# Graph attention on one core: who makes the addition's one-hots

## The edit

The one-hots of the addition were made on ACT: 14 instructions for |local - column| and one for relu(1 - that) over the whole block. Now DVE makes them, by one comparison (column == local) for each tile, in the order between product(i, 3) and weigh(i - 1). DVE first waits until the addition of block i-2, which read the same buffer, is done. The semaphore dist_got is gone.

```diff
@@ vector
+            def one_hots(i):
+                wait(dve, agg_done, i - 1)
+                for t in range(B):
+                    last = nc.vector.tensor_scalar(onehot[i % 2][:, t, :], iota_row[:, :], local[:, i, t:t + 1], None,
+                                                   ALU.is_equal)
+                last.then_inc(hot_got, 1)
...
                 if i < BLOCKS:
                     product(i, 2)
                     product(i, 3)
+                    one_hots(i)
                 if i > 0:
                     weigh(i - 1)
@@ scalar
-            def one_hots(i):
-                v = i % 2
-                for t in range(B):
-                    last = nc.scalar.activation(onehot[v][:, t, :], iota_row[:, :], ACT.Abs,
-                                                bias=local[:, i, t:t + 1], scale=-1.0)
-                last.then_inc(dist_got, 1)
-                act.wait_ge(dist_got, i + 1)
-                nc.scalar.activation(onehot[v][:, :, :], onehot[v][:, :, :], ACT.Relu, bias=one[:, 0:1],
-                                     scale=-1.0).then_inc(hot_got, 1)
...
-                if i < BLOCKS:
-                    one_hots(i)
```

More of the change, by code:

```diff
@@ L752, in attend @@
         wide_got, oT_got, qe_put, prod_got = sem("wide_got"), sem("oT_got"), sem("qe_put"), sem("prod_got")
-        dist_got, hot_got, starts_got = sem("dist_got"), sem("hot_got"), sem("starts_got")
+        hot_got, starts_got = sem("hot_got"), sem("starts_got")
         score_got, fwd_got, run_got = sem("score_got"), sem("fwd_got"), sem("run_got")
```

## What the kernel has to compute

```python
h = relu(layernorm(x))
q, k, v = h @ Wq + bq, h @ Wk + bk, h @ Wv + bv      # 8 heads of 32; q is scaled
s = einsum('edh,edh->eh', q[dst], k[src])
e = exp(s - segment_max(s, dst)[dst])
attn = e / segment_sum(e, dst)[dst]
x = x + segment_sum(attn[:, None, :] * v[src], dst).reshape(n, -1) @ Wo + bo
h = relu(layernorm(x))
msg = einsum('nf,rfo->rno', h, weight)[rel, src] * norm * sigmoid(gate[rel, src])
x = x + relu(segment_sum(msg, dst))
```

## Baseline

| what | value |
|---|---|
| median of 3 runs | 5850.01 us |
| lowest and highest | 5848.11, 5855.75 us |
| the profiled execution, its own time | 5859.47 us |
| its span | 5857.9 us |
| its mean granted PE clock | 0.857 |

### One profiled run, no edit

How to read it: one execution, slowest core, us unless ns; L and a number is a source line. 1 busy time by engine, 2 the same in 40 slices (tenths; PEclk the granted TensorE clock), 3 DMA queues, 4 the chain that set the end, 5 groups by cost and what they waited for, 6 DMA issues and landing times. The chain is left out here.

```text
span 5857.9 us, 61145 instructions
## 1 busy us (share of the span) xinstructions
PE 4329.1 (74%) x18733; PEld 3409.1 (58%) x18733; DVE 3264.8 (56%) x6715; ACT 2231.9 (38%) x4597; POOL 3204.0 (55%) x3356
## 2 busy tenths in 40 slices
PE   7788888888888888799999999645554554554554
PEld 5566666666666666588888888534443443443443
DVE  7688888888989888645545454322222222222222
ACT  5556655556555555455555555200000000000000
POOL 0377777777777777300000000377777777777776
PEclk9899999999989989899999999877777777777777
DMA  7777877777878777454454544444444444444443
GB/s 228 257 242 243 247 241 243 242 243 242 244 241 245 239 239 242 156 194 194 193 196 189 197 192 192 157 121 119 119 119 120 119 119 121 119 119 121 119 119 107
DMA packets 412716, 1083.33 MB, mean 185 GB/s; under 512 B 75045, under 2 KB 192862, under 8 KB 387300
## 3 DMA queue, kind: packets, MB, share of 16 engines
q0 software_dynamic: 214352, 659.52, 38.2%
q1 hardware_dynamic: 198036, 419.88, 19.8%
HBM read 789.97 MB, written 289.13 MB: 184 GB/s over the span
## 5 line engine op out<-in xcount | busy, mean ns | idle before, releaser
L1480 POOL DMA_INDIRECT msg_in<-msg_rows,msg_idx x1666 | 1590.6, 955 | 1848.8 <-POOLq L1071 1341.1
L810 POOL DMA_INDIRECT kvg<-kv_rows,src_idx x1666 | 1603.1, 962 | 674.2 <-issue 503.2
L1542 PE MATMUL sum_ps_c<-msg_in,hot 128*128 128x256 f32 x3332 | 1013.4, 477 | 1051.7 <-DMA msg_in<-msg_rows,msg_idx 1051.7
L1542 PEld LDWEIGHTS sum_ps_c<-msg_in,hot 128*128 128x128 f32 x3332 | 811.7, 248 | 1253.5 <-issue 1096.1
L1008 PE MATMUL sum_ps<-kvg,onehot 128*128 128x264 f32 x3332 | 930.9, 446 | 193.7 <-DVE kvg L893 193.7
L1008 PEld LDWEIGHTS sum_ps<-kvg,onehot 128*128 128x128 f32 x3332 | 734.8, 224 | 366.4 <-issue 215.3
L1498 DVE SCALAR_TENSOR_TENSOR result<-sums_c,x_in 128x256 f32<-128x256 f32 x119 | 50.8, 427 | 1600.0 <-ACT sums_c L1530 1600.0
L1530 ACT COPY sums_c<-sum_ps_c 128x256 f32<-128x256 f32 x119 | 44.3, 372 | 2072.7 <-PE sum_ps_c L1548 2037.4
L1376 PE MATMUL big_ps<-w_hi,h_hi 128*128 128x512 f32 x1568 | 665.2, 424 | 0.0
L998 PE MATMUL qe_ps<-q_win,onehotT 128*128 128x256 f32 x3332 | 520.5, 296 | 192.1 <-DVE kvg L833 188.7
L1376 PE MATMUL big_ps<-w_hi,h_lo 128*128 128x512 f32 x1568 | 622.3, 397 | 0.0
(11 more groups left out here) (197 smaller groups left out, 4671.3 us busy)
## 6 DMA issues: line engine op xcount, KB each, us to landing
msg_rows<-msg SPq DMA_DIRECT2D x196, 1024.0 KB, 3.9
local_wide<-local_rows SPq DMA_DIRECT2D x119, 448.0 KB, 5.2
kvg<-kv_rows,src_idx POOLq DMA_INDIRECT x1666, 4.0
msg_in<-msg_rows,msg_idx POOLq DMA_INDIRECT x1666, 2.8
kv_rows<-kv_two SPq DMA_DIRECT2D x48, 512.0 KB, 3.0
agg_rows<-sums SPq DMA_DIRECT2D x119, 132.0 KB, 3.3
hT_win<-hT_rows SPq DMA_DIRECT2D x119, 128.0 KB, 4.9
x_in<-x_rows SPq DMA_DIRECT2D x119, 128.0 KB, 2.3
```

The lines of the kernel that those rows point to most:

```text
L810: pool.indirect_dma_start(out=kv[u][:, t, 0:2 * D], out_offset=None, in_=kv_rows, in_offset=bass.IndirectOffsetOnAxis(ap=src_idx[:, i, t:t ...
L1480: pool.indirect_dma_start(out=msg[u][:, t, :], out_offset=None, in_=msg_rows, in_offset=bass.IndirectOffsetOnAxis(ap=msg_idx[:, i, t:t + 1 ...
L1542: last = nc.tensor.matmul(sum_ps[u][:, :], hot[u][:, t, :], msg[u][:, t, :], start=t == 0, stop=t == B - 1 and isinstance(i, int) and i == 0)
```

## Measured

The edit cost 7.5% of the run time.

| | before | after |
|---|---|---|
| median | 5851.96 us (8 runs) | 6291.74 us (8 runs) |
| lowest to highest | 5847.17 to 5855.75 us | 6286.21 to 6296.82 us |
| span of the profiled execution | 5857.9 us | 6289.1 us |
| its mean granted PE clock | 0.857 | 0.825 |

The ratio is 1.0752, with a 95% interval of 1.074 to 1.0763: 440 us slower. First the page of the kernel after: busy time and share of the span by engine, and the slices of DVE, ACT and the granted clock.

What follows compares the result with a forecast made beforehand. The prediction took VectorE (DVE) to bound attention. It added 357 us for the comparisons and 95 us for PE's clock to 5850, giving 6302 us; it predicted 6300 us, range 6180 to 6430.

Steps and rivals of the forecast that it cites:

- the slow form: In attention, an addition's 28 matmuls on PE taking 9.22 us, not 6.47, with the granted clock at 0.50 (1.2 GHz).
- step 3: PE's clock in attention: about 3 us more idle per block, more slow additions, 0.8 us more DVE wait per block, 95 us.
- The way to no slowdown: Comparisons at about 1.7 us, absorbed by waits before L859 and the exponents: about 5850 us; chances 0.01 faster, 0.02 within 0.2%.

## Looking back

### Why the prediction was right

The forecast was 6300 us, and 6292 us were measured: moving the one-hots (the 0/1 matrices with which TensorE adds edges into nodes) from ScalarE (ACT) to VectorE (DVE) made the kernel 440 us slower. The main cause is DVE's own time. The 14 comparisons lengthen its work by 2.91 us in each of the 119 blocks, 346 us, at a place where DVE never waits, just ahead of the weighing. The other 94 us are a longer wait of DVE for TensorE, whose addition now runs partly at 1.2 GHz in every block read.

1. "ACT's 15 instructions release nobody late, so taking them away saves nothing." Right. With these one-hots left out on both engines from the third block on the kernel took 5850.6 us, as before (5851.0 beside it). With ACT doing its old share and DVE the comparisons as well, it took 6294.4 us, as with the change.

2. "The comparisons cost their length in full, 3.0 us a block, 357 us." Right in kind and nearly in size. The weighing had no idle time before it, neither before nor after, and the addition, the border scan and the next weighing hang on it. DVE's time in a block without its waits rose from 16.45 to 19.36 us, 2.91 us or 346 us in all. The price came from an instruction of the same kind and length on one partition, which began 0.19 us ahead of its successor. 14 comparisons on 128 partitions needed 2.83 us up to the weighing in the block shown, 0.202 each, and 2.86 in the mean. The form with two operands, 0.262 each, would have given 3.67 us, too much. A control bears it out: with two more matmuls a block on TensorE in the kernel before and five more in the kernel with the change, DVE waited 149 us in attention in both, and the two were 327 us apart.

3. "TensorE idles about 3 us longer ahead of the addition, more blocks see the slow form, and DVE waits 0.8 us more per block, 95 us." The size was right, 0.79 us, 94 us, but partly by luck: 0.8 was picked between nothing and 1.6 us and not worked out. TensorE's idle time there went from 1.61 to about 4.4 us. The additions took 6.47 us in 41 of 107 blocks read before and 7.85 to 9.53 in the others; now they take 7.85 to 9.52 in all 107 read, and the border scan waits in 118 blocks, not in 73, about 1.9 us each time. Work put on TensorE in that idle time showed that the slow additions are a cost of their own: with five more matmuls a block the kernel with the change took 6121.6 us, 170 less. Two more in the kernel before took off 57 us.

4. The picture behind step 3 was too simple, though. With nine more matmuls TensorE no longer idled ahead of the addition, and the clock fell all the same, behind 1.5 us of idle time earlier in the block. The nine took up the slow stretch in place of the addition, which then needed 6.39 us in 108 of 110 blocks read. So the filled idle time does not keep the clock up in each block; it gives the clock time to come back before the work on which DVE waits. Nor does the clock need a long idle stretch to fall: with the comparisons moved to another place TensorE idled at most 0.75 us at a time in the block read, the clock fell to 0.50 behind 0.72 and 0.63 us of it, and 102 of 108 additions took 8.51 to 8.55 us. Why it falls in one block and not in the next, in the kernel before and with five matmuls more in the kernel after, stays open.

5. "The way to no slowdown is that comparisons at half the price vanish in DVE's waits." They had neither the price nor the place. Moved ahead of the border scan, where DVE waits, they took off 178 us (6113.9 us), but not by running in the wait: they write the buffer that the running addition reads, and waited for it 1.3 us a block. The gain was that DVE waited for the addition's end only, and no longer for the transposes behind it and once more after the scan: 159 us in all and not 310.

The Trainium skill, "TensorE: Matmul & The Clock Gate", section "What's actually happening", says that throttled is the default state and that activity releases it. The runs agree as far as they go: the granted clock came back to 1.00 while TensorE was at work, in the change's kernel within the addition, in the filled one within the added matmuls.

The Trainium skill, "VectorE: DVE Perf Modes", section on the TRN2 errata, gives VectorE 58 + FD/Accel cycles at 0.96 GHz for an instruction with operands in SBUF, where FD is the number of elements and Accel the multiplier of the performance mode; its tier table puts tensor_scalar on f32 at 2x. By that a comparison of 128 elements would be an estimated (58 + 64) / 0.96 = 127 ns; the trace has 202 from start to start, and that counts. With an Accel of 1 the estimate would be 194 ns and lie close, but that is no proof of one element a cycle: another tensor_scalar of this kernel, f32 with one per-partition operand, took 1121 ns for 119x1792, where 1792 cycles of 0.96 GHz alone would be an estimated 1867 ns.

### What to carry to other kernels

Before work is moved off a half-idle engine, look at the engine that takes it, at the very place. Here that engine set the pace and had 0.0 us of idle time ahead of the next instruction, and the moved work was paid in full, with a quarter on top (440 us for 346). Before work is moved within that engine's order toward a wait, see whether the wait is also the one for the buffer that the work writes. And when a producer is slowed, look at the consumer's clock: here TensorE idled 4.4 us ahead of its addition in place of 1.6, every addition read took at least 7.85 us in place of 6.47 in some, and DVE waited for the end of it.

### What the runs showed of the hardware

Mean granted clock and time do not go together: 0.75 in attention with the comparisons moved took 6114 us, 0.92 with nine added matmuls took 6118, and 0.82 in the kernel after 6292. What went with the time was how long DVE stood still in attention: 159, 138 and 310 us.

Work added to TensorE made both kernels faster: nine more matmuls a block, 18 passes in the trace (235.6 us between 900 and 1860 us), still left the kernel 174 us below the one without them.

From the first of 14 to the next instruction, comparisons with one per-partition operand took 2.86 us in the mean after the change, 0.204 each. With two such operands and a multiplication, in the collecting stage of the kernel before, it was 3.60 us, 0.257 each, both on 128x128 in f32. The 53 ns are the second operation or its operand; no run separates them.
